# Writing out the batch loop of a perceiver's cross attention, with a separate instruction order for each engine

## The chip, the cores and the metric

The kernel runs on one core of a Trainium2 chip. The metric is the device time of one execution, in microseconds (us). A core has five engines that run side by side, each through its own list of instructions, and that meet only through semaphores: PE (TensorE, the matrix engine; its weight loads are shown apart as PEld), DVE (VectorE), ACT (ScalarE), POOL (GpSimd) and SP (SyncE, which here only starts transfers). PE writes into PSUM, eight banks of 128 partitions by 512 float32 columns; ACT and DVE read the banks; POOL works on the on-chip memory alone.

## The reference

`reference()` is a network of two layers on a small latent array `x` (16 batches, 64 tokens, 128 features) and a long context `ctx` (16 batches, 1601 tokens, 128 features). Each of its steps normalizes `x` and adds a result: cross attention to the context with 16 heads of 8 features, self attention, a mixture of experts; then a second cross block with linear attention, a sparse self attention and a quantized feed-forward with a convolution. Only the parts that read the context are touched here:

```python
# layer 0: softmax attention of 64 queries to 1601 keys, for each of 16 batches and 16 heads
q = (x @ Wq + bq);  k = (context @ Wk + bk);  v = (context @ Wv + bv)      # heads of 8
attn = softmax(einsum('bhld,bhsd->bhls', q, k) / sqrt(8), axis=-1)
out = einsum('bhls,bhsd->bhld', attn, v).reshape(b, l, E) @ Wp + bp
# layer 1: linear attention; its keys come from the same context
K = einsum('bsq,hqd->bhsd', mem, Wk2);  A = einsum('bhsd,bhse->bhde', softmax(K / 2, axis=-1), V)
```

## The kernel before, in words

The inputs are in three packed constant tables and the context itself. A short opening normalizes `x`, makes the queries and the first batch's keys and values. Then comes the context loop over the 16 batches, and after it a long rest with everything that works on the latent array alone.

Within the context loop the work of a batch is cut into items, each with a letter and a number, and every engine has its share of each item. On PE:

- T0 to T3: transposes of the batch's context (13 tiles of 128 tokens, the last of 65) into a bank. ACT copies the bank to `ctxT` (L430), of which there is one buffer.
- K0 to K3: the keys, 512 tokens at a time (K3: 65 tokens). DVE adds the bias on the way to `kT` (L468), two buffers; POOL casts them to bf16 into `kTb` (L509, L510), one buffer.
- V0 to V6: values of layer 0 and keys of layer 1 together, two tiles of tokens at a time. ACT copies both (L445, L446).
- M0 to M31: bf16 scores, 400 columns each, of which only the largest per row is wanted: DVE takes the maximum of the bank (L474). They give softmax its shift. M0 needs `Qzb`, the queries in blocks that POOL writes (L504), one buffer, and the cast keys.
- D0: turns the 32 maxima (L367); DVE makes the shift `NM` of it (L482).
- S0 to S6: float32 scores of two tiles of tokens, minus the shift, into four fixed banks (0 to 3). ACT takes the exponential of all four in one instruction (L437), which frees them for the next S.
- P0 to P6: the exponentials times the values, into bank 4. After P6 ACT copies bank 4 out (item E, L454).
- G0: the softmax of the layer-1 keys times the raw context (26 matmuls, L408). Its softmax is X on DVE (maximum, L486), a subtraction on POOL (L515), Y on ACT (exponential, L457), four sums on POOL (L525), Z on DVE (reciprocal, L490), a product on POOL (L531). G0's end lets SP load the context of the batch after next into the same raw buffer (L544), of which there are two.
- F0, for two batches at once: row sums of the attention spread over rows (L417); DVE takes reciprocals and multiplies (L493, L495).

T, K, V, M, D, G and F rotate through banks 5, 6 and 7. Before PE writes such a bank it waits until the item that held it three places earlier was read (T_evac, K_evac, V_evac, m_reduced, r_ready and so on). One table, `ORDER` (L267 to L275), gives the order of the items, and every engine walks through it and takes those it has a share in; only POOL has a fixed order of its own. In one pass through the table the maxima are those of batch b+1 while the scores and products are those of batch b; T0 belongs to batch b+2 and S0 to b+1. The loop's body holds two passes, and `Fori` runs it seven times; one more pass for batch 14 follows, and a closing part does the rest of batch 15 together with the start of the later work. Inside the body the values of waits depend on the loop's counter, so PE, ACT and DVE have register instructions between their others.

Of the kernel before, what the change touches and what calls it, by code (L numbers as in the profile page):

```python
# [47 lines left out]
def perceiver_kernel(nc, ctx_in, early_in, late_in, vecs_in, out):  # L48
    with ExitStack() as stack:
# [275 lines left out]
        def pe_context(pe, b, par, looped=False):  # L325

            held = {}
            for it in spun:
                if it[0] != "F" and (looped or 0 <= batch_of(it, b - 1) < NB):
                    held[BANKS[it]] = [(it[0], int(it[1:]), batch_of(it, b - 1))]  # L330
            if par == 0:
                held[BANKS["F0"]].append(("F", 0, b - 1))
            for it, kind, i, m, mpar in items(b, par, looped):
                if kind in ROTATES:
                    for k, j, mm in held.get(BANKS[it], []):

                        pe.wait_ge(s[EVAC[k]], evac_value(k, j, mm))
                    held[BANKS[it]] = [(kind, i, m)]
                pe_item(pe, kind, i, m, mpar, bank(it) if kind in ROTATES else None, looped)
# [1553 lines left out]
```

## Time and profile before

| what | value |
|---|---|
| median of 3 runs (lowest, highest) | 1051.94 us (1048.9, 1060.26) |
| the profiled execution's own time | 1059.3 us |
| its span, first to last instruction | 1057.5 us |
| mean granted TensorE clock over the span | 0.902 of full speed |
| busy: PE, PEld, DVE, ACT, POOL | 87%, 57%, 55%, 41%, 25% |
| instructions executed | 25,774 |

The busy share of an engine is averaged over the opening (to about 36 us), the context loop (to about 625 us) and the rest. PE's ends are modelled, so a busy PE need not be working at its peak. In the timeline rows of the section below, a row's first number is the start in us, the second the time from the first start to the last end of the merged instructions, and the bracket at the end the idle time of the engine ahead of it and what ended it; `issue` means that the engine waited for nothing that the profile shows. The difference between the starts of two rows in sequence is what an item costs its engine.

### The profile page before, as it was taken

The page shows a single profiled execution, that of the slowest core. Times are in us where ns is not written, and L with a number is a line of the kernel's source. Part 1 is how long each engine was busy: PE and PEld are TensorE (multiplying, and loading weights), DVE is VectorE, ACT ScalarE, POOL GpSimd, SP SyncE. Part 2 cuts the span into 40 slices and gives each one's busy share as a digit, 9 for nine tenths or more (in the row PEclk, how much of TensorE's full clock was granted, in tenths as well). Part 3 has the DMA queues.
Part 4 walks back from the last instruction along what each step waited for, and adds up shares of the span by engine and source line. Part 5 has one row for each costly group of instructions (what it writes and reads, how often), then busy time and mean ns, then how long its engine had stood idle before and what let it go on. Part 6 is the DMA issues. An engine that isn't in the chain of part 4 may idle for free.

```text
span 1057.5 us, 25774 instructions
## 1 busy us (share of the span) xinstructions
PE 917.9 (87%) x10743; PEld 605.6 (57%) x10743; DVE 578.0 (55%) x1101; ACT 438.1 (41%) x605; POOL 268.1 (25%) x305
## 2 busy tenths in 40 slices
PE   8899899899899899899899999697899669878854
PEld 5466566566566566566566566464644458645643
DVE  4756556455555555556556663526368543344386
ACT  3454555454455454555455554323210112232343
POOL 4243243243233243243243433103000000111000
PEclk9899999899999999999999999858689888777865
DMA  7000000010010010000000000000000000000000
GB/s 293 1 33 7 29 33 17 18 33 4 31 33 2 33 33 3 32 33 16 20 33 18 17 1 2 2 2 1 2 0 1 1 1 1 1 1 1 2 1 20
DMA packets 4382, 21.44 MB, mean 20 GB/s; under 512 B 672, under 2 KB 1712, under 8 KB 4144
## 3 DMA queue, kind: packets, MB, share of 16 engines
q1 hardware_dynamic: 4272, 19.72, 5.1%
q8 instruction: 100, 1.64, 0.6%
q14 instruction: 10, 0.08, 0.0%
HBM read 19.19 MB, written 0.52 MB: 19 GB/s over the span
## 4 chain that ended last, share of the span: by engine, by line
PE 72%; DVE 14%; issue 7%; ACT 6%; POOL 1%; DVEq 0%; ACTq 0%; POOLq 0%
PE PS L399 10%; PE PS L353 9%; PE PS L386 8%; PE PS L363 7%; PE PS L408 4%; PE PS L347 4%; PE PS L220 3%; DVE mx L474 3%; PE PS L381 3%; PE PS L669 2%; PE PS L322 2%; ACT arena L729 2%; PE PS L1008 2%; PE PS L859 2%; PE PS L658 2%
## 5 line engine op out<-in xcount | busy, mean ns | idle before, releaser
L474 DVE TENSOR_REDUCE mx<-PS 128x1 f32<-128x400 f32 (+1 forms) x480 | 249.4, 567 | 142.7 <-PE PS L363 142.7
L437 ACT ACTIVATE arena<-PS 128x2048 f32<-128x2048 f32 (+1 forms) x112 | 196.6, 1756 | 132.2 <-PE PS L386 132.2
L363 PE MATMUL PS<-kTb,Qzb 32*128 32x400 bf16 (+1 forms) x480 | 107.1, 336 | 14.5 <-DVE mx L474 8.1
L353 PE MATMUL PS<-early,arena 128*128 128x256 f32 (+1 forms) x416 | 118.8, 405 | 0.7
L386 PE MATMUL PS<-Qz,kT 32*128 32x256 f32 (+1 forms) x1664 | 115.7, 379 | 0.0
L399 PE MATMUL PS<-arena 128*32 128x192 f32 (+3 forms) x3328 | 114.4, 276 | 0.1
L399 PEld LDWEIGHTS PS<-arena 128*32 128x32 f32 (+1 forms) x3328 | 82.5, 110 | 38.9 <-issue 23.6
L263 POOL TENSOR_TENSOR rstd<-rstd,vecs 128x4 f32<-128x4 f32 x22 | 22.7, 1032 | 277.2 <-DVE rstd L250 277.2
L386 PEld LDWEIGHTS PS<-Qz,kT 32*128 32x128 f32 (+1 forms) x1664 | 87.6, 184 | 4.4
L353 PEld LDWEIGHTS PS<-early,arena 128*128 128x128 f32 (+1 forms) x416 | 68.1, 185 | 35.6 <-issue 20.5
L468 DVE TENSOR_SCALAR kT<-PS,vecs 128x512 f32<-128x512 f32 (+1 forms) x60 | 38.0, 632 | 78.7 <-PE PS L347 78.7
L363 PEld LDWEIGHTS PS<-kTb,Qzb 32*128 32x128 bf16 x480 | 33.6, 91 | 74.3 <-DVE mx L474 51.1
L445 ACT ACTIVATE arena<-PS 128x256 f32<-128x256 f32 (+1 forms) x112 | 41.0, 366 | 74.1 <-PE PS L353 74.1
L347 PE MATMUL PS<-arena,early 128*128 128x512 f32 (+1 forms) x128 | 63.7, 582 | 5.9 <-ACT arena L430 4.9
L525 POOL TENSOR_TENSOR arena<-arena 128x832 f32<-128x832 f32 (+2 forms) x48 | 56.6, 1179 | 32.4 <-ACT arena L457 29.9
L504 POOL TENSOR_TENSOR Qzb<-qT,vecs 128x256 bf16<-128x256 f32 x16 | 9.9, 617 | 204.6 <-DVE NM L482 203.4
L430 ACT ACTIVATE arena<-PS 128x512 f32<-128x512 f32 x64 | 31.5, 504 | 58.1 <-PE PS L322 58.1
L322 PE MATMUL PS<-early,arena 128*128 128x128 f32 (+1 forms) x208 | 38.2, 302 | 19.9 <-issue 17.8
L515 POOL TENSOR_TENSOR arena<-arena,KM 128x1664 f32<-128x1664 f32 x16 | 48.5, 3029 | 20.5 <-DVE KM L486 20.5
L531 POOL TENSOR_TENSOR arena<-arena,KS 128x1664 f32<-128x1664 f32 x16 | 48.4, 3027 | 18.9 <-DVE KS L490 18.9
L322 PEld LDWEIGHTS PS<-early,arena 128*128 128x128 f32 (+1 forms) x208 | 26.5, 153 | 41.4 <-issue 34.3
L408 PEld LDWEIGHTS PS<-arena 128*128 128x128 f32 (+1 forms) x416 | 48.9, 192 | 1.1 <-issue 0.3
(294 smaller groups left out, 1338.2 us busy)
## 6 DMA issues: line engine op xcount, KB each, us to landing
arena<-ctx_in SPq DMA_DIRECT2D x16, 768.0 KB
late<-late_in SPq DMA_DIRECT2D x1, 4941.0 KB, 17.9
early<-early_in SPq DMA_DIRECT2D x1, 960.0 KB, 4.7
arena<-ctx_in SPq DMA_DIRECT2D x16, 32.5 KB
out<-arena SPq DMA_DIRECT2D x2, 256.0 KB, 2.0
vecs<-vecs_in SPq DMA_DIRECT2D x1, 35.5 KB, 4.5
```

Source lines behind the costliest of these rows:

```text
L322: mm = pe.transpose(J[:, (t % 4) * P:(t % 4) * P + r], raw[par][0:r, t, :], ident[0:r, 0:r])
L347: pe.matmul(J[:, 0:c.stop - c.start], W["x0_Wk"], ctxT[:, c], start=True, stop=True)\
L353: mm = pe.matmul(J[0:r, (t % 2) * 256:(t % 2) * 256 + 256], ctxT[:, t * P:t * P + r], W["x0_WvK2"], start=True, stop=True)
L363: pe.matmul(J[:, 0:c.stop - c.start], Qzb[h, 2 * pair:2 * pair + 2, :], kTb[h, c], start=True, stop=True).then_inc(s["m_done"], 1)
L386: mm = pe.matmul(PS[0:r, g, (t % 2) * 256:(t % 2) * 256 + 256], kT[mpar][h, t * P:t * P + r], Qz[mpar][h, :, :], start=False, stop=True, s ...
L399: mm = pe.matmul(PV[32 * g:32 * g + 32, c0:c1], VK[mpar][0:r, t, 40 * g + w0:40 * g + w0 + 32], p[0:r, g, (t % 2) * 256 + c0:(t % 2) * 256 ...
L408: mm = pe.matmul(J[:, 0:P], raw[mpar][0:r, t, :], K2[mpar][0:r, t, :], start=(t == 0), stop=(t == CT - 1))
L437: act.activation(PR[(mpar + i) % 2][0:r, :, 0:256 * len(ts)], PS[0:r, 0:4, 0:256 * len(ts)], ACT.Exp).then_inc(s["exp_done"], 1)
L474: dve.tensor_reduce(mx[:, g, pair, chunk:chunk + 1], J[:, 0:c.stop - c.start], AX_X, ALU.max)\
L515: pool.tensor_tensor(k2, k2, spread_k2(KM), ALU.subtract).then_inc(s["k2_centred"], 1)
L525: pool.tensor_tensor(new, half[:, :, :, 0:n], half[:, :, :, n:2 * n], ALU.add).then_inc(s["k2_sum"], 1)
L531: pool.tensor_tensor(k2, k2, spread_k2(KS), ALU.mult).then_inc(s["sk_ready"], 1)
```

## The change

The one table and the loop are replaced by a table for each engine, and the loop is written out: every engine's program now holds the instructions of all 16 batches in a line, with fixed numbers in the waits. `+1` behind an item means that it belongs to the batch after b, `+2` to the one after that; B is a cast of keys on POOL, Q the two writes of query blocks, C, U and R the subtraction, the sums and the product.

```diff
-        ORDER = """
-            T1 K0 T2 K1
-            S1 K2 M0 M1 P0 M2 M3 T3 M4 M5
-            S2 Y0 M6 M7 K3 M8 M9 P1 M10 M11 V0 M12 M13
-            S3 M14 M15 V1 M16 M17 Z0 P2 M18 M19 V2
-            S4 M20 M21 V3 M22 M23 P3 M24 M25 V4 G0
-            S5 M26 M27 V5 P4 M28 M29 V6 M30 M31
-            S6 P5 D0 P6 E0 T0 S0 X0 F0
-            """.split()
-        AHEAD = {"T0": 2, "S0": 1}
+        PE_ORDER = """
+            V0+1 K1+1 K2+1 M2+1 M3+1 S1 M4+1 M5+1 P0 M6+1 M7+1 V1+1 M8+1 M9+1 S2 M10+1 M11+1 P1 V2+1 M12+1 M13+1
+            P2 M14+1 M15+1 S3 M16+1 M17+1 G0 V3+1 M18+1 M19+1 S4 M20+1 M21+1 P3 M22+1 M23+1 V4+1 V5+1 K3+1 V6+1
+            T0+2 M24+1 M25+1 S5 M26+1 M27+1 P4 M28+1 M29+1 T1+2 S6 M30+1 M31+1 P5 P6 D0+1 K0+2 T2+2 T3+2 S0+1
+            M0+2 M1+2 F0
+            """
+        ACT_ORDER = """
+            V0+1 Y0 S1 V1+1 S2 V2+1 S3 G0 V3+1 S4 V4+1 V5+1 V6+1 T0+2 S5 T1+2 S6 E0 T2+2 T3+2 S0+1
+            """
+        DVE_ORDER = """
+            F0+-1 K1+1 K2+1 M2+1 M3+1 M4+1 M5+1 M6+1 M7+1 M8+1 M9+1 M10+1 Z0 M11+1 M12+1 M13+1 M14+1 M15+1 M16+1
...
+            K0+2 X0+1 M0+2 M1+2
+            """
+        POOL_ORDER = """
+            B1+1 U0 B2+1 R0 B3+1 Q0+2 Q1+2 B0+2 C0+1
+            """
...
+        spun = [it for it in sequence(PE_ORDER) if it[0] in ROTATES]
+        BANKS = {it: PS[:, 5 + k % 3, :] for k, it in enumerate(spun)}
+        BEFORE = {it: old for old, it in zip(spun, spun[3:])}
...
+        def pe_context(pe):
+            for it in sequence(PE_ORDER):
+                if it in BEFORE:
+                    kind, i, m = BEFORE[it]
+                    pe.wait_ge(s[EVAC[kind]], evac_value(kind, i, m))
+                pe_item(pe, *it, BANKS.get(it))
...
-            with pe.Fori(0, n_loop - 1, 2) as bb:
-                pe_context(pe, bb, 0, True)
-                pe_context(pe, bb + 1, 1, True)
-            pe_context(pe, NB - 2, 0)
+            pe_context(pe)
...
-            with sp.Fori(0, n_loop - 1, 2) as bb:
-                for par in range(2):
-                    sp.wait_ge(s["G_done"], bb + par + 1)
-                    load_ctx(sp, bb + par + 2, par)
+            for n in range(2, NB):
+                sp.wait_ge(s["G_done"], n - 1)
+                load_ctx(sp, n, n % 2)
```

The same replacement is made for ACT, DVE and POOL. The buffers, the number of banks, the arithmetic and the code after the context loop stay as they were, but for POOL's subtraction of the last batch, which moves from the closing part to the end of the table.

Three places are shown as the instruction lists have them (a line of dots stands for the further instructions of an item and for register instructions). First PE at the seam between two batches, from the turned maxima (L367; L361 in the change) on. Before:

```order
L367 MATMUL PS<-ident_b,Mx 128x128 [waits max_ready]
L399 MATMUL PS<-arena 32x192 [waits exp_done]
...
L322 MATMUL PS<-early,arena 128x128 [waits raw_in0]
...
L381 MATMUL PS<-NM,ones_b 128x512 [waits exp_done,K_evac,q_blocks]
...
L386 MATMUL PS<-Qz,kT 128x256 x8
...
L322 MATMUL PS<-early,arena 128x128 [waits T_evac]
...
L347 MATMUL PS<-arena,early 128x512 [waits T_evac,m_reduced]
L322 MATMUL PS<-early,arena 128x128 [waits r_ready]
...
L347 MATMUL PS<-arena,early 128x512 [waits T_evac]
```

The change, with the same items on the lines 361 (D), 341 (K), 324 (T), 375 and 380 (S), 357 (M) and 347 (V):

```order
L361 MATMUL PS<-ident_b,Mx 128x128 [waits max_ready,T_evac]
L341 MATMUL PS<-arena,early 128x512 [waits T_evac,m_reduced]
L324 MATMUL PS<-early,arena 128x128 [waits m_reduced]
...
L324 MATMUL PS<-early,arena 128x65 [waits r_ready]
L375 MATMUL PS<-NM,ones_b 128x512 [waits K_evac,exp_done,q_blocks,r_ready]
...
L380 MATMUL PS<-Qz,kT 128x256 x8
L357 MATMUL PS<-kTb,Qzb 128x401 [waits q_blocks,kb_ready,K_evac]
...
L347 MATMUL PS<-early,arena 128x256 [waits T_evac]
```

The transposes T0 and T1 have left the seam (they stand ahead of D, in the batch before), T3 comes before the first maxima instead of among them, and K0 no longer stands right behind the transposes it reads.

Second, PE among the maxima of the first two chunks of columns. Before:

```order
L363 MATMUL PS<-kTb,Qzb 128x401 [waits m_reduced]
...
L322 MATMUL PS<-early,arena 128x65 [waits m_reduced]
...
L381 MATMUL PS<-NM,ones_b 128x512 [waits exp_done]
...
L386 MATMUL PS<-Qz,kT 128x256 x8
...
L363 MATMUL PS<-kTb,Qzb 128x401 [waits T_evac]
...
L347 MATMUL PS<-arena,early 128x65 [waits T_evac,m_reduced]
...
L363 MATMUL PS<-kTb,Qzb 128x400 [waits kb_ready,m_reduced]
...
L399 MATMUL PS<-arena 32x192 [waits exp_done]
```

The change:

```order
L393 MATMUL PS<-arena 32x192 [waits o_evac,V_evac,exp_done]
...
L357 MATMUL PS<-kTb,Qzb 128x401 [waits m_reduced] x2
L347 MATMUL PS<-early,arena 128x256 [waits T_evac,m_reduced]
...
L357 MATMUL PS<-kTb,Qzb 128x400 [waits kb_ready,m_reduced]
L357 MATMUL PS<-kTb,Qzb 128x400 [waits m_reduced]
L375 MATMUL PS<-NM,ones_b 128x512 [waits exp_done]
...
L380 MATMUL PS<-Qz,kT 128x256 x8
```

Where the short T3 and K3 parted two pairs of maxima, a whole V, S or P now parts every two pairs.

Third, ACT at the start of a batch. Before:

```order
L430 ACTIVATE arena<-PS 128x512 [waits T_done]
...
L437 ACTIVATE arena<-PS 128x2048 [waits score_done]
...
L430 ACTIVATE arena<-PS 128x65 [waits T_done]
...
L437 ACTIVATE arena<-PS 128x2048 [waits pv_done]
L457 ACTIVATE arena<-arena 128x1664 [waits k2_centred]
```

The change (L432 is the exponential of S, L440 and L441 the copies of V, L452 is Y):

```order
L432 ACTIVATE arena<-PS 128x2048 [waits score_done]
L440 ACTIVATE arena<-PS 128x2x4x32 [waits V_done]
L441 ACTIVATE arena<-PS 128x256
L452 ACTIVATE arena<-arena 128x1664 [waits k2_centred]
L432 ACTIVATE arena<-PS 128x2048 [waits pv_done,score_done]
```

Y stood behind the exponentials of S1 and S2; it now stands behind that of S0 and ahead of that of S1.

## Rows read from the trace of the kernel before

**Rows 1.** The page's part on busy time, share of the span and instructions.
```profile
PE 917.9 (87%) x10743; PEld 605.6 (57%) x10743; DVE 578.0 (55%) x1101; ACT 438.1 (41%) x605; POOL 268.1 (25%) x305
```

**Rows 2.** Stretches from D to D: us, busy time per engine (count), clock, DMA share, GB/s.
```profile
35.59:73.70 38.11, 36.46 (x426) 23.42 (x426) 21.94 (x40) 19.25 (x26) 13.77 (x16) 0.92 0.07 23
110.73:152.03 41.30, 36.88 (x517) 24.41 (x511) 23.18 (x42) 20.52 (x29) 13.77 (x16) 1.00 0.07 22
152.03:188.99 36.96, 35.07 (x452) 22.64 (x447) 21.93 (x40) 20.30 (x29) 13.72 (x16) 1.00 0.08 24
188.99:232.80 43.81, 39.73 (x515) 25.82 (x511) 23.18 (x42) 20.51 (x29) 13.77 (x16) 0.92 0.07 21
```

**Rows 3.** Instructions reading Mx: count, shortest/median/longest ns, first and last start.
```profile
L367 PE MATMUL PS<-ident_b,Mx x16: 229/229/264, 35.6 to 624.6; 128*128 128x128 bf16 x16
```

**Rows 4.** Waits in 36 to 640 us: total us, times, longest.
```profile
PE PS L322 <- issue: 17.8, 6, 3.3
```

**Rows 5.** Timeline of PE at two seams where the loop's body starts again.
```profile
113.25 1.96 PE L417 MATMUL PS<-E,Sel 128*32 128x128 f32 x64
118.50 0.65 PE L322 MATMUL PS<-early,arena 128*128 128x128 f32 x4 [3.29 <-issue]
...
277.21 0.91 PE L322 MATMUL PS<-early,arena 128*128 128x128 f32 x4 [2.97 <-issue]
277.91 1.91 PE L347 MATMUL PS<-arena,early 128*128 128x512 f32 x2
```

**Rows 6.** Timeline of PE in a batch inside the body.
```profile
237.98 1.10 PE L347 MATMUL PS<-arena,early 128*128 128x512 f32 x2 [0.70 <-ACT arena L430]
...
242.54 0.45 PE L363 MATMUL PS<-kTb,Qzb 32*128 32x401 bf16 x2
243.13 0.28 PE L322 MATMUL PS<-early,arena 65*128 65x65 f32 x1
243.61 0.82 PE L363 MATMUL PS<-kTb,Qzb 32*128 32x401 bf16 x2 [0.21 <-DVE mx L474]
244.10 0.55 PE L381 MATMUL PS<-NM,ones_b 32*128 32x512 bf16 x4
...
245.19 0.33 PE L363 MATMUL PS<-kTb,Qzb 32*128 32x401 bf16 x2
245.45 0.43 PE L347 MATMUL PS<-arena,early 128*128 128x65 f32 x2
...
247.00 1.08 PE L399 MATMUL PS<-arena 128*32 128x192 f32 x32
248.01 0.34 PE L363 MATMUL PS<-kTb,Qzb 32*128 32x400 bf16 x2
248.28 1.13 PE L353 MATMUL PS<-early,arena 128*128 128x256 f32 x4
```

**Rows 7.** Timeline of DVE in the same batch.
```profile
242.03 3.02 DVE L474 TENSOR_REDUCE mx<-PS 128x1 f32<-128x401 f32 x6
```

**Rows 8.** Timeline of ACT in the same batch.
```profile
235.47 1.88 ACT L437 ACTIVATE arena<-PS 128x2048 f32<-128x2048 f32 x1 [0.63 <-PE PS L386]
237.24 1.08 ACT L430 ACTIVATE arena<-PS 128x512 f32<-128x512 f32 x2
247.35 1.58 ACT L457 ACTIVATE arena<-arena 128x1664 f32<-128x1664 f32 x1
```

**Rows 9.** Timeline of POOL in the same batch.
```profile
235.37 3.03 POOL L515 TENSOR_TENSOR arena<-arena,KM 128x1664 f32<-128x1664 f32 x1 [0.49 <-DVE KM L486]
249.02 3.70 POOL L525 TENSOR_TENSOR arena<-arena 128x832 f32<-128x832 f32 x3 [1.70 <-ACT arena L457]
```

**Rows 10.** Timeline of SP: the issue of a context load.
```profile
226.31 0.33 SPq L544 DMA_DIRECT2D arena<-ctx_in  x1
```

**Rows 11.** DMA in 222 to 240 us, 40 slices: busy share in tenths.
```profile
DMA  0000100000069599940000000100000000000000
```

**Rows 12.** The page's DMA queues: packets, MB, share of 16 engines.
```profile
q8 instruction: 100, 1.64, 0.6%
```

More of the change, by code:

```diff
@@ L266, in norm_pool, with sequence @@
             yield 0
-        ORDER = """
-            T1 K0 T2 K1
-            S1 K2 M0 M1 P0 M2 M3 T3 M4 M5
-            S2 Y0 M6 M7 K3 M8 M9 P1 M10 M11 V0 M12 M13
-            S3 M14 M15 V1 M16 M17 Z0 P2 M18 M19 V2
-            S4 M20 M21 V3 M22 M23 P3 M24 M25 V4 G0
-            S5 M26 M27 V5 P4 M28 M29 V6 M30 M31
-            S6 P5 D0 P6 E0 T0 S0 X0 F0
-            """.split()
-        AHEAD = {"T0": 2, "S0": 1}
+        PE_ORDER = """
[9 more added lines that the diff above has]
+            F0+-1 K1+1 K2+1 M2+1 M3+1 M4+1 M5+1 M6+1 M7+1 M8+1 M9+1 M10+1 Z0 M11+1 M12+1 M13+1 M14+1 M15+1 M16+1
+            M17+1 M18+1 M19+1 M20+1 M21+1 M22+1 M23+1 K3+1 M24+1 M25+1 M26+1 M27+1 M28+1 M29+1 M30+1 M31+1 D0+1
+            K0+2 X0+1 M0+2 M1+2
[3 more added lines that the diff above has]
+            """
+        OPENING = "TKVMQB"
+        def sequence(order):
+            for b in range(-2, NB - 1):
+                for token in order.split():
+                    name, _, ahead = token.partition("+")
+                    kind, i, m = name[0], int(name[1:]), b + int(ahead or 0)
+                    if m < (1 if kind in OPENING else 0) or m >= NB or (kind == "F" and m % 2 == 0):
+                        continue
+                    yield kind, i, m
         ROTATES = "TKVMDGF"
@@ L323, in pe_transposes, with pe_item @@
             mm.then_inc(s["T_done"], 1)
[L325 to L339, printed above, removed]
-        def pe_item(pe, kind, i, m, mpar, J, looped=False):
+        def pe_context(pe):
[4 more added lines that the diff above has]
+                pe_item(pe, *it, BANKS.get(it))
+        def pe_item(pe, kind, i, m, J):
+            mpar = m % 2
             if kind == "T":
@@ L531, in pool_scale, with pool_context @@
             pool.tensor_tensor(k2, k2, spread_k2(KS), ALU.mult).then_inc(s["sk_ready"], 1)
-        def pool_context(pool, b, par):
-            pool.wait_ge(s["r_ready"], b + 1)
-            pool_queries(pool, b + 1, Qzb)
-            pool_queries(pool, b + 1, Qz[1 - par])
-            pool_centre(pool, b, par)
-            for i in range(4):
-                pool_keys(pool, b + 1, 1 - par, i)
-            pool_sum(pool, b, par)
-            pool_scale(pool, b, par)
+        def pool_context(pool):
+            for kind, i, m in sequence(POOL_ORDER):
+                if kind == "Q" and i == 0:
+                    pool.wait_ge(s["max_ready"], m)
+                    pool_queries(pool, m, Qzb)
+                elif kind == "Q":
+                    pool.wait_ge(s["r_ready"], m)
+                    pool_queries(pool, m, Qz[m % 2])
+                elif kind == "B":
+                    pool_keys(pool, m, m % 2, i)
+                elif kind == "C":
+                    pool_centre(pool, m, m % 2)
+                elif kind == "U":
+                    pool_sum(pool, m, m % 2)
+                elif kind == "R":
+                    pool_scale(pool, m, m % 2)
         def load_ctx(eng, n, par):
@@ L1772, in _ @@
             pool.wait_ge(s["q_ready"], 2)
[L1773 to L1776 removed]
+            pool_context(pool)
             for f in range(2):
```

117 lines of the change are left out of this document (43 added, 74 removed).

## The prediction, made before the changed kernel was run

> **What bounds the kernel now.** I read the busy shares first: PE is busy 87% of the span, the next engine 55% [rows 1]. A share says nothing about single stages, so I went to the context loop. The matmul D stands once in every batch; its 16 starts go from 35.6 to 624.6 us [rows 3], so 15 steps from batch to batch take 589.0 us, more than half of the span. The steps alternate [rows 2]: one inside the loop's body takes 36.96 us, with PE busy 35.07 of it at clock 1.00 (the 2.4 GHz level); one that goes through the end of the body takes 41.30 or 43.81. In both DVE is busy for 22 to 23 us, ACT for 21, POOL for 14. So PE is the engine to follow, and the others matter only where PE waits for them. Then I read PE's timeline, at the seam and inside a batch, and compared what an item costs where nothing disturbs it with what it costs where it waits.
>
> **First part: the loop's return.** Every second batch has F, 1.96 us of PE (113.25 to 115.21), and behind it PE stands still: 3.29 us, 2.97 us, ended by nothing but issue [rows 5]. There are six such stops with 17.8 us in all [rows 4]. After some of them PE is slow for a while: a pair of K matmuls takes 1.91 us [rows 5] against 1.10 [rows 6], and the mean clock of that step is 0.92 instead of 1.00 [rows 2], that is, a part of it runs at 1.2 GHz after the stop. Together: 15 steps of 36.96 and seven F of 1.96 would be 554.4 + 13.7 = 568.1 us; the real 589.0 are 20.9 more. Of this the first step has 38.11 - 36.96 = 1.2 [rows 2], where PE starts slow after the opening; that stays. The six returns are left with 19.7 us, of which 17.8 is the stop. Without a loop no engine returns, so I take 19.5 off. The program that is written out must be fetched as it runs, but that is so now: 1.64 MB of instructions in 100 packets came in [rows 12], which over 25,774 executed instructions is 64 bytes each, so the body is fetched again in every round, and PE's other stretches show no such stop.
>
> The Trainium skill, Advanced Engine Details and Errata, Control Flow Timing, gives some 51 ns for an unconditional branch and 108 ns for a compare and branch. By that page six returns would cost under 1 us and this part would bring next to nothing (the sum below would end at about 1021). The rows disagree, at 2.97 and 3.29 us a stop, and the rows decide.
>
> **Second part: PE's waits inside a batch.** There are two places [rows 6].
> (a) At the seam K1 starts 0.70 us late. ACT copies T1 and T2 in one go only after the exponential of S0, which takes 1.88 us from 235.47 [rows 8], and K1 reads what T1 left. In the change T0 and T1 run in the batch before, between other items; T2 and T3 are copied ahead of S0's exponential, and K2 reads them only after S0, two maxima, V0 and K1. This wait goes: 0.70.
> (b) From 242.54 to 247.00 PE has four pairs of maxima, T3, S2 and K3: 4.46 us. An undisturbed pair costs 0.27 (248.01 to 248.28), T3 0.28, S2 1.09 (244.10 to 245.19), K3 0.43 [rows 6]: 4 x 0.27 + 0.28 + 1.09 + 0.43 = 2.88. So 1.58 is waiting, for DVE: it needs 0.50 us for a maximum (3.02 for six [rows 7]), 1.0 for a pair, and T3 and K3 are too short to cover that. In the change a V, S or P of at least 1.0 us (V 1.07, the spacing of P 1.01 from 247.00 to 248.01, S 1.09) parts every two pairs, so 1.3 us come to every pair, against 1.0 that DVE needs. Goes: 1.58.
> Both together 2.28 per batch, 34.2 over 15 batches. Each remaining item is the same instruction as before, so PE keeps about 34.7 us of work per batch and 1.96 for every F.
>
> **What is moved, and what covers it.** I followed the new order through one batch with these durations, from D at 0. K0 starts at 0.2 and DVE has its keys at about 2.0, X follows until 3.9, POOL casts the keys until 2.8; M0 comes up on PE at 3.1 (K0, T2, T3 and S0 ahead of it): covered by 0.3. POOL subtracts for 3.03 us [rows 9] until 7.0, ACT's Y takes 1.58 [rows 8] until 8.5, and only then comes the exponential of S1, 1.88, until 10.4; PE reaches S2 at about 10.7: covered by 0.3, by 2 more in a batch with F. The sums on POOL (3.70 and a short one [rows 9]) then end at 12.7, DVE's Z at 13.5; Z stands in DVE's list between M10 and M11, and PE would need that DVE is through with M11 at 14.4. The product ends at 16.6, G0 starts at 17.2. T0 needs a context load that starts when G0 ends. It lands now 3.8 us after its issue (issue at 226.31 [rows 10], last busy slice ends at 222 + 18 x 0.45 = 230.1 [rows 11]); ten items, 7.2 us, lie between. The register instructions between PE's items vanish too. No row shows their cost apart. It is bounded below by 0 and above by a quarter of what the 16 pairs cost (16 x 0.27 = 4.3, so 1 us per batch); the nearest row is the undisturbed pair [rows 6], in which such instructions already stand, so I take 0.
>
> Every cover holds, but four by 0.3 to 0.9 us, in a chain across four engines, and I can't place the starts better than 0.3. So I put waits of 0.2 us per batch back, 3 us; bounds are 0 and 1 us per batch.
>
> **The sum.** 19.5 + 34.2 - 3 = 50.7 us. The rest after the loop is not touched. Against the profiled execution's own 1059.3 us that is 1008.6; that execution stands 7.4 above the median of the three runs, which were spread over 11 us. Against the median, 1051.94 - 50.7 = **1001 us**. With the bounds (0 to 15 us put back, up to 15 gained from the register instructions, a few from the spread of runs) this case goes from 988 to 1013.
>
> **Rivals.**
> 1. *The chain lags.* ACT works its list in order: in the place of wait (a) a copy stood behind an exponential that PE did not need yet. In the change S1's exponential stands behind Y, Y behind POOL's subtraction, this behind X, and X now behind K0's keys. If that chain ends 1 to 2 us later than I reckoned, beyond its cover of 0.3, PE stops at S2 and, by Z, at the maxima behind M11, in each of 15 batches by 1 to 2 us: 15 to 30 us back, **1016 to 1031 us**. For it: the short covers. Against it: a batch with F has 2 us more. (The Trainium skill, TensorE: Matmul & The Clock Gate, in the section on the architecture of the array, states that ACT and DVE are strict first-in, first-out queues, while PE may pull weight loads ahead; wait (a) agrees.)
> 2. *Only the loop pays.* The waits move on but stay as long: DVE is as slow as before, and what it does at T3 and K3 now it does elsewhere. Then only 19.5 goes: **1032 us**. Against it: DVE has 14 us per batch free, and after the change no two pairs are closer than 1.0 us.
> 3. *The written-out program starves PE: slower.* One packet of 16.4 KB holds 257 instructions. PE executes some 960 per batch (517 matmuls and 511 weight loads in a batch with F, 452 and 447 without [rows 2]), 3.7 packets. If each packet stopped PE as a return does now, by 3 us, 11 us per batch would come: 15 x 11 = 165, less 53.7, **about 1163 us**. It decides from 53.7 / 15 / 3.7 = 1 us per packet on. Against it: the body of 1,900 instructions on PE is as long a straight stretch, and has no stop.
>
> **Chances.** Forecast 0.72, first rival 0.17, second 0.08, third 0.03. The range takes in the forecast's bounds and most of the first rival, 988 to 1024; it leaves out the second and third and some of the tails, 0.17 in all. A measurement of this kernel can tell about 1% from no change, 10.5 us. All cases but the third are faster by more than that; for waits that eat up nearly everything I keep a little: faster 0.93, same 0.04, slower 0.03.
>
> **What would show it.** Starts of D some 34.7 to 35.0 us apart, 36.7 to 37.0 with F, the 16th near 574 us; no issue stop at the seams, clock 1.00 throughout the loop; DVE's waits for PE spread evenly; no idle time of PE at K1, at T3 or K3. The first rival would show as PE idle at S2, released by ACT, or at maxima released by DVE just behind Z; the second as DVE waits on other pairs; the third as issue idle time at places with no semaphore. I am wrong if D's steps without F stay above 36 us.

## The result, and the profile after

| | before | after |
|---|---|---|
| median of the runs (lowest, highest) | 1053.56 us (1048.9, 1060.26; 4 runs) | 969.97 us (969.84, 974.87; 4 runs) |
| ratio after to before, 95% interval | | 0.9213 (0.9154 to 0.9273) |
| loop, first to last start of D, profiled execution | 589.0 us [rows 3] | 498.8 us |
| a step without F, with F | 36.96; 40.9 to 43.8 with the return [rows 2] | 32.62; 34.0 |

The kernel became 84 us faster; 51 were forecast, with 988 us as the lower end. The page of the changed kernel, its span, busy times and instruction queue:

```profile
span 968.0 us, 24113 instructions
PE 859.8 (89%) x10741; PEld 597.4 (62%) x10743; DVE 583.5 (60%) x1101; ACT 440.7 (46%) x605; POOL 267.5 (28%) x305
...
q8 instruction: 85, 1.39, 0.6%
```

PE's count of matmuls is the old one but for two missing records [rows 1], yet it is busy for 58 us less. A stretch counts as busy while at least one matmul runs by its record, and the records are as long as before: a matmul of a maximum lasts 0.34 us in both kernels. So the same matmuls overlap more. That is the first sign that an item's cost is not the length of its own instructions, and that a wait can hide in matmuls that overlap less, without idle time. The instruction queue moved less, not more [rows 12].

The starts of D, and three stretches from D to D (us; busy time of PE, PEld, DVE, ACT, POOL; granted clock; DMA): the first step, one without F and one with F.

```profile
L361 PE MATMUL PS<-ident_b,Mx x16: 229/229/230, 35.4 to 534.2; 128*128 128x128 bf16 x16
...
35.40:68.07 32.67, 32.31 (x447) 22.59 (x448) 22.31 (x40) 20.13 (x28) 13.90 (x17) 1.00 0.07 27
267.91:300.53 32.62, 32.26 (x453) 22.53 (x447) 22.30 (x40) 20.52 (x28) 13.71 (x17) 1.00 0.08 27
300.53:334.60 34.07, 33.71 (x518) 24.28 (x512) 23.46 (x42) 20.73 (x28) 13.72 (x17) 1.00 0.08 26
```

The loop gave 90.2 us back; the rest after it is unchanged (433.8 us against 432.9). The clock is 1.00, the 2.4 GHz level, in every step, the first one too, which had 0.92 before [rows 2]; the 1.2 us that this first step was to keep are gone with it. DVE, ACT and POOL work as long per step as before; PE's 35.07 have become 32.26. Nearly no wait of PE is left in the loop (waits in 36 to 570 us: total us, times, longest; two of the three stand in the last step, the one for NM just behind the last D; two shorter ones are left out):

```profile
PE PS L375 <- ACT arena L432: 0.7, 1, 0.7
PE PS L375 <- DVE NM L478: 0.5, 1, 0.5
PE PS L357 <- ACT arena L441: 0.5, 1, 0.5
```

PE's timeline around G0 shows where the shorter steps come from; the next row's start minus a row's own is what that item costs:

```profile
283.21 0.34 PE L357 MATMUL PS<-kTb,Qzb 32*128 32x400 bf16 x2
283.21 0.55 PE L375 MATMUL PS<-NM,ones_b 32*128 32x512 bf16 x4
...
284.30 0.33 PE L357 MATMUL PS<-kTb,Qzb 32*128 32x400 bf16 x2
284.69 3.17 PE L402 MATMUL PS<-arena 128*128 128x128 f32 x26
287.70 1.03 PE L347 MATMUL PS<-early,arena 128*128 128x256 f32 x4
288.66 0.34 PE L357 MATMUL PS<-kTb,Qzb 32*128 32x400 bf16 x2
288.67 0.55 PE L375 MATMUL PS<-NM,ones_b 32*128 32x512 bf16 x4
...
289.76 0.33 PE L357 MATMUL PS<-kTb,Qzb 32*128 32x400 bf16 x2
```

A pair of maxima directly ahead of an S costs 0.00 us (283.21) or 0.01 (288.66 to 288.67): the S starts with it and takes no longer (1.09, from 283.21 to 284.30 and from 288.67 to 289.76). The next pair, behind the S, costs 0.39 ahead of G0. Summed over a step without F by such differences, maxima cost 3.8 us and keys 3.0; before it was 6.0 and 3.4. The prediction had put every undisturbed pair at 0.27 [rows 6]. The Trainium skill, TensorEngine Tiling (Array Packing), Tiling Modes, states that different tiles can execute weight loads and matmuls in parallel, and that a change of the tiling mode drains the engine. The maxima and S are both `32*128` in these rows, the V, G and P around them are not, and the overlap at 288.66 agrees with the first half; no run here shows a drain by itself.

The chain of waits over four engines, from the timelines of ACT and POOL in the batch that starts with D at 267.91:

```profile
274.77 1.59 ACT L452 ACTIVATE arena<-arena 128x1664 f32<-128x1664 f32 x1 [1.53 <-POOL arena L511]
276.27 1.86 ACT L432 ACTIVATE arena<-PS 128x2048 f32<-128x2048 f32 x1
...
281.52 3.03 POOL L527 TENSOR_TENSOR arena<-arena,KS 128x1664 f32<-128x1664 f32 x1 [0.22 <-DVE KS L486]
```

Y ends 8.4 us after D, the exponential of S1 10.2, and S2 starts at 10.36 (278.27 in PE's timeline); the product ends 16.6 after D and G0 starts at 16.8. The chain arrives in time, with 0.1 to 0.2 us to spare.

### The profile page after: what moved, and what is told of

Its sections match the earlier page's. It is cut to its first block, busy times and chain, and to the rows that moved or that the text cites. A ratio compares the mean times of both kernels' runs of the same rounds, so it can differ in the third digit from the quotient of the medians.

```text
span 968.0 us, 24113 instructions
## 1 busy us (share of the span) xinstructions
PE 859.8 (89%) x10741; PEld 597.4 (62%) x10743; DVE 583.5 (60%) x1101; ACT 440.7 (46%) x605; POOL 267.5 (28%) x305
## 4 chain that ended last, share of the span: by engine, by line
PE 71%; DVE 14%; ACT 10%; issue 3%; POOL 1%; another core or an unknown queue 0%; DVEq 0%; ACTq 0%; POOLq 0%
PE PS L347 9%; PE PS L393 9%; PE PS L380 8%; PE PS L402 5%; PE PS L357 5%; PE PS L341 5%; PE PS L220 3%; ACT arena L432 3%; PE PS L672 3%; PE PS L375 2%; ACT arena L732 2%; PE PS L1011 2%; PE PS L324 2%; PE PS L661 2%; PE PS L862 2%
## 5 line engine op out<-in xcount | busy, mean ns | idle before, releaser
L432 ACT ACTIVATE arena<-PS 128x2048 f32<-128x2048 f32 (+1 forms) x112 | 196.4, 1753 | 106.1 <-PE PS L380 106.1
L380 PE MATMUL PS<-Qz,kT 32*128 32x256 f32 (+1 forms) x1664 | 120.6, 375 | 0.0
L347 PE MATMUL PS<-early,arena 128*128 128x256 f32 (+1 forms) x416 | 112.6, 396 | 0.0
L380 PEld LDWEIGHTS PS<-Qz,kT 32*128 32x128 f32 (+1 forms) x1664 | 95.8, 182 | 1.4
L357 PE MATMUL PS<-kTb,Qzb 32*128 32x400 bf16 (+1 forms) x480 | 89.8, 334 | 0.8 <-ACT arena L441 0.5
L347 PEld LDWEIGHTS PS<-early,arena 128*128 128x128 f32 (+1 forms) x416 | 69.5, 185 | 16.7 <-DVE mx L470 5.4
L440 ACT ACTIVATE arena<-PS 128x256 f32<-128x256 f32 (+1 forms) x112 | 41.1, 367 | 45.6 <-PE PS L347 45.0
L521 POOL TENSOR_TENSOR arena<-arena 128x832 f32<-128x832 f32 (+2 forms) x48 | 56.9, 1185 | 12.7 <-ACT arena L452 10.2
L375 PE MATMUL PS<-NM,ones_b 32*128 32x512 bf16 (+1 forms) x448 | 54.5, 370 | 3.1 <-ACT arena L432 0.7
L505 POOL TENSOR_TENSOR idle<-vecs 128x1 f32<-128x1 f32 x64 | 12.3, 192 | 158.8 <-DVE kT L464 157.6
L341 PE MATMUL PS<-arena,early 128*128 128x512 f32 (+1 forms) x128 | 53.7, 520 | 0.0
L402 PE MATMUL PS<-arena 128*128 128x128 f32 (+1 forms) x416 | 50.7, 279 | 0.9
L732 ACT ACTIVATE arena<-PS 128x2048 f32<-128x2048 f32 x12 | 22.5, 1876 | 54.0 <-PE PS L661 54.0
```

Of the source, the lines that this page charges most:

```text
L341: pe.matmul(J[:, 0:c.stop - c.start], W["x0_Wk"], ctxT[:, c], start=True, stop=True)\
L347: mm = pe.matmul(J[0:r, (t % 2) * 256:(t % 2) * 256 + 256], ctxT[:, t * P:t * P + r], W["x0_WvK2"], start=True, stop=True)
L357: pe.matmul(J[:, 0:c.stop - c.start], Qzb[h, 2 * pair:2 * pair + 2, :], kTb[h, c], start=True, stop=True).then_inc(s["m_done"], 1)
L375: pe.matmul(PS[0:r, g, 0:256 * len(ts)].rearrange("p (t c) -> p t c", c=256), ones_b[h, 0:r], minus, start=True, stop=False, skip_group_ch ...
L380: mm = pe.matmul(PS[0:r, g, (t % 2) * 256:(t % 2) * 256 + 256], kT[mpar][h, t * P:t * P + r], Qz[mpar][h, :, :], start=False, stop=True, s ...
L402: mm = pe.matmul(J[:, 0:P], raw[mpar][0:r, t, :], K2[mpar][0:r, t, :], start=(t == 0), stop=(t == CT - 1))
```

## The experiments

The first theory, A: what an item costs PE depends on the item beside it (its neighbours); the new order took away about 2.3 us of waits a step, as forecast, and about 2 more through neighbours. Rivals: register instructions between PE's items had cost the rest (B at first), or the rest too was waiting that groups of matmuls hide. Ratios are to runs of the kernel before. Steps are compared rather than whole times where a few us matter: the intervals of ratios between 0.913 and 0.93 overlap that of the changed kernel, and in the profiled executions the first D stands at 35.2 to 36.1 us in some kernels and at 39.6 to 40.1 in others, though none changes the opening.

### The old order, written out

```diff
         PE_ORDER = """
-            V0+1 K1+1 K2+1 M2+1 M3+1 S1 M4+1 M5+1 P0 M6+1 M7+1 V1+1 M8+1 M9+1 S2 M10+1 M11+1 P1 V2+1 M12+1 M13+1
+            T1+1 K0+1 T2+1 K1+1 S1 K2+1 M0+1 M1+1 P0 M2+1 M3+1 T3+1 M4+1 M5+1
...
```

ACT, DVE and POOL get the old sequence too; POOL's query blocks wait for `r_ready` instead of `max_ready`.

> The old order of items on all engines, written out without a loop (banks rotate without the break at the seam). Theory A (what an item costs PE depends on its neighbours, so the extra gain came with the new order): only the six returns go; a step from D to D without F stays at 36.9 to 37.0 us, with F 38.9; about 1035 us. Theory B (the register instructions of the loop's body slowed PE, so the extra gain came with the writing out): steps fall by 2 us to about 35.0, with F 36.9; about 1005 us.

Measured: 1031.76 us, ratio 0.9774 (0.9708 to 0.9841). The steps from D to D take 36.84 us without F and 37.96 with F.

So without register instructions a step is shorter by only 0.12 us (36.96 to 36.84), and theory B fell. The loop itself gives 27.8 us (589.0 to 561.2), the order the other 62.4. Most of the 27.8 came from the six steps with the return, which are 2.9 to 5.9 us shorter, 25.2 in all; the last step with F gave 1.0 and the first one 0.55. An F adds only 1.12 us to a step, not its own 1.9: behind F the wait of K1 for ACT is gone. The trace of before has this wait in seven of its 15 steps, none of them with F (waits in 36 to 620 us):

```profile
PE PS L347 <- ACT arena L430: 4.9, 7, 0.7
```

### The new order in a loop

```diff
-            for it in sequence(PE_ORDER):
...
-                pe_item(pe, *it, BANKS.get(it))
...
+            with eng.Fori(0, 11, 2) as bb:
+                for it in sequence(order, 2, 4):
+                    item(Looped(eng), it, (it[0], it[1], Late(it[2], 1, bb)))
```

PE, ACT and DVE walk two passes of the table in a loop; the first and last passes stay written out.

> The new order, but batches 2 to 13 in a loop of two batches per round on PE, ACT and DVE, with waits against registers as before and five returns; POOL and SP stay written out. Theory A: a step without a return stays at 32.6 us and only the five returns come back, at 3.2 us each as before: about 986 us. Theory B: 2 us more for each of 12 batches as well, steps of 34.6: about 1010 us.

Measured: 1003.13 us, ratio 0.9486 (0.9424 to 0.9549). Inside the loop, steps without F and without the return take 32.61 to 32.63 us, as when written out: once more no price for register instructions. Steps with the return take 39.5 to 40.7 instead of 34.0, 5.5 to 6.7 us more for each of five returns. PE's largest wait, and a step with a return:

```profile
PE PS L395 <- issue: 18.0, 5, 4.0
...
171.84:211.32 39.48, 35.53 (x517) 25.29 (x511) 23.46 (x42) 20.62 (x28) 13.72 (x17) 0.96 0.08 23
```

A stop is 3.6 us here (3.0 before [rows 4]), and the clock of the step falls below 1.00. The 3.2 us a return that I expected were too few for this order; what makes a return dearer here than in the old order (4.2 on average) was not separated.

### Fewer pairs ahead of S, and three ahead of S

```diff
-            V0+1 K1+1 K2+1 M2+1 M3+1 S1 M4+1 M5+1 P0 M6+1 M7+1 V1+1 M8+1 M9+1 S2 ...
+            V0+1 K1+1 K2+1 S1 M2+1 M3+1 P0 M4+1 M5+1 V1+1 M6+1 M7+1 V2+1 S2 ...
...
```

The rest of the batch follows the same rule, and ACT's list follows PE's.

> The changed kernel with the same items, written out, but every S stands right behind a K, V, P or T; no pair of maxima stands right ahead of an S (5 pairs did); pairs are still parted by at least one S, P, V or G but for one place. Theory A: a pair that now costs 0.00 to 0.16 us ahead of an S costs 0.27 elsewhere, and the S behind a V or P has to wait for its drain: 1.0 to 1.5 us per batch, steps of 33.6 to 34.1, about 985 to 992 us. Theory B: no change, 970 us.

```diff
-            V0+1 K1+1 K2+1 M2+1 M3+1 S1 M4+1 M5+1 P0 M6+1 M7+1 V1+1 M8+1 M9+1 S2 ...
+            V0+1 K1+1 K2+1 M2+1 M3+1 S1 P0 M4+1 M5+1 V1+1 M6+1 M7+1 M8+1 S2 ...
...
```

The rest follows the same rule, and DVE's list follows PE's.

> The changed kernel with three maxima ahead of S2, S3, S4 and S5 and fewer elsewhere. Theory A: about four more maxima per batch run for nearly nothing, 0.5 us per batch less if DVE keeps up with three in a row: steps of 32.1, about 962 us. Theory B: no change, 970 us; slower if DVE does not keep up.

Measured: 1030.63 us for the first (ratio 0.9742, 0.9675 to 0.9809; steps 36.53 and 38.02), 1003.94 for the second (0.948, 0.9411 to 0.955; steps 34.75 and 36.29). Both missed their forecast; the waits show a common reason, that a large reordering makes new ones. The largest waits in 40 to 560 us, of the first and then of the second kernel (there L354 is M, L438 and L422 ACT's copies of V and T):

```profile
PE PS L361 <- DVE Mx L474: 11.5, 13, 0.9
PE PS L357 <- DVE mx L470: 6.6, 14, 0.5
```

```profile
PE PS L354 <- ACT arena L438: 12.5, 30, 0.5
PE PS L354 <- ACT arena L422: 5.8, 14, 0.4
```

In the first, 2.1 of the 3.9 us a step are such waits; the rest has the direction of A but proves little. In the second, three maxima behind a P and ahead of an S cost 0.02 us together, but where a V or T stands ahead of them the third needs the bank that V or T has just filled.

### One pair moved by one place

```diff
-            P2 M14+1 M15+1 S3 M16+1 M17+1 G0 V3+1 M18+1 M19+1 S4 M20+1 M21+1 P3 M22+1 M23+1 V4+1 V5+1 K3+1 V6+1
+            P2 M14+1 M15+1 S3 M16+1 M17+1 G0 M18+1 M19+1 V3+1 S4 M20+1 M21+1 P3 M22+1 M23+1 V4+1 V5+1 K3+1 V6+1
```

> The changed kernel with one edit in TensorE's order: the pair of maxima M18, M19, which stands between V3 and S4 (V3 M18 M19 S4), goes ahead of V3 (M18 M19 V3 S4). Every instruction, every helper engine's order and every wait stays; no copy and no maximum comes late by it. Theory A (what an item costs on TensorE depends on what stands beside it, and a pair of maxima is nearly free only directly ahead of a product S): the pair costs about 0.26 to 0.5 us more and S4, now behind a V, up to 0.16 us, so a step without F goes from 32.62 to between 32.9 and 33.1 us, and the kernel from 970 to between 975 and 977.5 us. Rival B (an item costs the same wherever it stands, and the steps are shorter only because waits went): 970 us, steps of 32.6.

Measured: 978.56 us (977.35 to 980.41, 6 runs), ratio 0.923 (0.9192 to 0.9269). PE's timeline at the place:

```profile
289.07 3.17 PE L402 MATMUL PS<-arena 128*128 128x128 f32 x26
292.17 0.34 PE L357 MATMUL PS<-kTb,Qzb 32*128 32x400 bf16 x2
292.61 1.13 PE L347 MATMUL PS<-early,arena 128*128 128x256 f32 x4
293.67 0.39 PE L375 MATMUL PS<-NM,ones_b 32*128 32x512 bf16 x4
```

From G0 to S4 it takes 4.60 us; in the changed kernel the same three items take 3.98 (284.69 to 288.67). The pair costs 0.44 instead of 0.01, and G and V 0.1 more each. Steps became 33.26 and 34.63, 0.64 longer without F and with it. But the edit was not as clean as I had written: V3 now takes the bank of G0, and ACT's copy of G0 ends just before V3 starts:

```profile
292.27 0.28 ACT L445 ACTIVATE GT<-PS 128x128 f32<-128x128 f32 x1 [1.34 <-PE PS L402]
```

Other pairs ahead of a V cost 0.27 here, so some 0.17 of the 0.64 is this hidden wait and 0.47 the neighbours, an estimate, inside the 0.26 to 0.5 that A expected for the pair. The step is above the 33.1 that A allowed, by about this wait. Rival B has 0.

### T1 alone moved ahead, in the old order

```diff
-            T1+1 K0+1 T2+1 K1+1 S1 K2+1 M0+1 M1+1 P0 M2+1 M3+1 T3+1 M4+1 M5+1
+            K0+1 T2+1 K1+1 S1 K2+1 M0+1 M1+1 P0 M2+1 M3+1 T3+1 M4+1 M5+1
...
-            S6 P5 D0+1 P6 T0+2 S0+1 F0
+            S6 P5 D0+1 P6 T0+2 T1+2 S0+1 F0
...
```

The edit is against the old order written out; ACT's list is changed alike.

> The order of the kernel before, written out (that alone gave 1031.8 us, steps of 36.84 without F and 37.96 with F), with one move: the second transpose group T1 and its copy on ScalarE stand ahead of the last products S0 instead of behind them. Theory A (the 0.70 us for which the keys K1 wait is the copy of T1 behind the exponential of S0, and F hides this wait where it stands): a step without F becomes about 36.15 us, one with F stays near 37.9, together 8 times 0.7: about 1026 us. Rival: the wait comes back elsewhere (K0's copy, or the exponential of S0 that now starts later holds S1): 1030 us or more, steps of 36.7 or more.

Measured: 1024.58 us, ratio 0.966 (0.9607 to 0.9712); steps 35.95 and 38.0. The wait of 0.70 is gone and 0.2 with it, in steps without F alone, as expected.

### Maxima over half the columns, in the old order and in the new

```diff
-  dve.tensor_reduce(mx[:, g, pair, chunk:chunk + 1], J[:, 0:c.stop - c.start], AX_X, ALU.max)
+  dve.tensor_reduce(mx[:, g, pair, chunk:chunk + 1], J[:, 0:(c.stop - c.start) // 2], AX_X, ALU.max)
```

> The order of the kernel before, written out (1031.8 us alone; steps of 36.84 us without F and 37.96 with F), with one change: VectorE's maximum reads half the columns of each bank (200 of 400), so its 0.57 us become about 0.33; the output is then another. TensorE's own work and its order stay. Theory A (of the 4.2 us that the new order took from a step, 2.3 were waits, 0.70 of them for ScalarE and about 1.6 for VectorE, and 1.9 are neighbours): the 1.6 us go at the most, a step without F becomes 35.2 to 35.6 us and the kernel 1007 to 1013 us. Rival W (all of what I call neighbours is waiting for VectorE that the records hide inside groups of matmuls): a step falls to about 33.5 us, the kernel to about 980 us.

> The changed kernel with VectorE's maxima over half the columns (200 of 400; the output is then another), TensorE's order and work as they are. Theory A (what is left of waiting for VectorE is the difference between steps without and with F in the items V0, K1 K2, M12 M13, 0.5 us, and some 0.2 behind S1): a step without F goes from 32.62 to between 31.9 and 32.2 us, one with F from 34.0 to between 33.7 and 34.0: 962 to 967 us. Rival: VectorE holds TensorE in no place (970 us), or in every pair that costs over 0.1 us, which would give steps of 30 us and about 930 us.

The edit is made in the old order written out and in the changed kernel.

Measured, old order: 1008.68 us, ratio 0.9523 (0.949 to 0.9556), steps 35.35 and 36.47. New order: 966.66 us, ratio 0.913 (0.9098 to 0.9162), steps 32.57 and 33.52. A maximum took 0.358 us instead of 0.567. The old order came out as A expected; in the new one the whole time did, but not the steps: without F they gained less than expected, with F more. PE in the old order, among the first maxima, in a step where the rows of before had groups of 0.82 us [rows 6]:

```profile
229.04 0.34 PE L357 MATMUL PS<-kTb,Qzb 32*128 32x401 bf16 x2
229.31 0.28 PE L324 MATMUL PS<-early,arena 65*128 65x65 f32 x1
229.83 0.61 PE L357 MATMUL PS<-kTb,Qzb 32*128 32x401 bf16 x2 [0.25 <-DVE mx L470]
```

Waiting for DVE was worth at least 1.49 us of the old step, with F and without; most of it was never shown as idle time, but inside groups (0.59 and 0.48 us for two pairs became 0.27 and 0.28). It was not all: with the faster maxima on both sides, steps with F still differ by 2.95 us (36.47 to 33.52), of which only 0.46 are recorded idle time of PE in the old order. That leaves 2.5 us for neighbours and for waits that are still hidden. The rival that called all of it waiting, with steps of 33.5 in the old order, fell. Row differences summed by item over one step with F:

| us per step with F | M | K | S | V | P | D | T | G | F | idle |
|---|---|---|---|---|---|---|---|---|---|---|
| old order, half the columns | 4.29 | 3.58 | 7.55 | 6.87 | 6.82 | 0.17 | 1.84 | 3.00 | 1.89 | 0.46 |
| new order, half the columns | 3.07 | 2.91 | 7.29 | 6.63 | 6.68 | 0.07 | 1.97 | 3.01 | 1.89 | 0 |

In the new order eleven pairs cost 0.26 to 0.31 us here and the five directly ahead of an S 0.00 to 0.06. In the old order three pairs stand directly ahead of an S (0.27, 0.01 and 0.11), so two more such places make only some 0.5 of the maxima's 1.2. Of the keys' 0.67 some 0.4 are K3, which in the new order stands between two V and costs 0.17, and in the old one 0.58 between two pairs of maxima. PE in the changed kernel:

```profile
293.13 0.33 PE L341 MATMUL PS<-arena,early 128*128 128x65 f32 x2
293.30 0.60 PE L347 MATMUL PS<-early,arena 128*65 128x256 f32 x2
```

The old order's row is not free of waits. Two weight loads of maxima there, one of the pair ahead of S2 and one of the pair behind K3, still wait for DVE:

```profile
266.58 0.09 PEld L357 LDWEIGHTS PS<-kTb,Qzb 32*128 32x128 bf16 x1 [0.18 <-DVE mx L470]
268.52 0.09 PEld L357 LDWEIGHTS PS<-kTb,Qzb 32*128 32x128 bf16 x1 [0.28 <-DVE mx L470]
```

These two pairs cost 0.27 and 0.54 us (0.01 and 0.27 where nothing waits), K3 0.58 (0.43 at its best [rows 6]), the pairs ahead of V6 and S6 0.38 and 0.11, and two P 0.07 and 0.12 more than the rest. So up to 1.1 of the 2.5 us may still be waiting, and neighbours make 1.4 to 2.5 us a step, an estimate from these rows.

In the new order steps without F hardly gained. PE's timeline in such a step:

```profile
148.58 0.40 PE L375 MATMUL PS<-NM,ones_b 32*128 32x512 bf16 x4 [0.16 <-ACT arena L432]
...
155.09 3.14 PE L402 MATMUL PS<-arena 128*128 128x128 f32 x26 [0.27 <-POOL arena L527]
```

With DVE quicker, S2 waits for the exponential of S1 and G0 for POOL's product: the chain, hidden with 0.1 to 0.2 us to spare, is the next bound. In steps with F, where it has 1.5 us more, the 0.5 us came.

### POOL's subtraction 1.2 us later

```diff
                 elif kind == "C":
+                    pool.wait_ge(s["k2_max"], m + 1)
...
+                    for k in range(2):
+                        pool.tensor_copy(spare[:, k, :], xT[:, 0:HALF]).then_inc(s["spared"], 1)
                     pool_centre(pool, m, m % 2)
```

> The changed kernel with two extra casts of 128x512 on GpSimd (0.61 us each by the trace of the changed kernel) between the end of the wait for the column maxima and the subtraction of the context softmax, so that this subtraction, ScalarE's exponential of the context keys, the exponential of S1 and the sums all come 1.2 us later. Theory A (the chain is covered, but by 0.14 us only where no F stands in the step, and by about 1.5 us where F does): a step without F becomes about 33.7 us (TensorE waits about 1.1 us ahead of S2), one with F stays at 34.0, together 8 times 1.1, about 8.5 us: 978 to 980 us. Rival C (the chain has more room than the trace seems to show, or the product on GpSimd that G0 needs is what is late too): 970 us if there is more room; over 982 us if steps with F become longer as well.

Measured: 985.64 us (977.49 to 988.94), ratio 0.9279 (0.9217 to 0.9341). The steps are 33.73 without F and 34.01 with F, as theory A had them (33.7 and 34.0). The whole time is 6 to 8 us above the forecast; in the profiled execution the first D stands at 40.1 instead of 35.4, 4.7 us later, and what follows the loop takes 3.5 more. PE at S2 in a step without F:

```profile
288.48 0.40 PE L376 MATMUL PS<-NM,ones_b 32*128 32x512 bf16 x4 [0.71 <-ACT arena L433]
```

### Three orders that were to be better

Three maxima behind a product:

```diff
-            V0+1 K1+1 K2+1 M2+1 M3+1 S1 M4+1 M5+1 P0 M6+1 M7+1 V1+1 M8+1 M9+1 S2 M10+1 M11+1 P1 V2+1 M12+1 M13+1
+            V0+1 K1+1 K2+1 M2+1 M3+1 S1 M4+1 M5+1 V1+1 P0 M6+1 M7+1 M8+1 S2 M9+1 M10+1 V2+1 P1 M11+1 M12+1 M13+1 S3
...
```

> The changed kernel with another order on TensorE, followed by ScalarE and VectorE: each product S stands directly behind a weighted sum P and three maxima (P M M M S), with a pair of maxima and one V between S and the next P, so that a copy of V on ScalarE has at least 2 us until the third maximum takes its bank. 22 of 32 maxima stand directly ahead of an S (10 in the changed kernel). Theory A (maxima cost 0.00 to 0.1 us there, 0.26 to 0.5 elsewhere; no new wait): the maxima of a batch go from 3.8 to between 2.3 and 2.8 us, a step without F from 32.62 to between 31.4 and 31.9, the kernel from 970 to between 951 and 959 us. Rival B (cost does not depend on place): 970 us. Rival D (three maxima in a row bring waits for VectorE or for the copies of V, as they did in the kernel with three ahead of S): 968 us or more, with idle time of TensorE behind VectorE or ScalarE of over 1 us a step.

A pair behind a product:

```diff
-            V0+1 K1+1 K2+1 M2+1 M3+1 S1 M4+1 M5+1 P0 M6+1 M7+1 V1+1 M8+1 M9+1 S2 M10+1 M11+1 P1 V2+1 M12+1 M13+1
+            V0+1 K1+1 K2+1 M2+1 M3+1 S1 M4+1 M5+1 V1+1 P0 M6+1 M7+1 S2 M8+1 M9+1 V2+1 P1 M10+1 M11+1 S3
...
```

> The changed kernel in an order where every product S but S0 stands directly behind a pair of maxima that follows a weighted sum P or the keys (P M M S M M V), six such pairs a batch instead of five, and never three maxima in a row. Theory A: five to six pairs at 0.00 to 0.06 us, ten at about 0.3: the maxima of a step without F go from 3.8 to between 3.1 and 3.4 us, the step from 32.62 to between 31.9 and 32.3: 960 to 966 us. Rival D (the V behind a pair that follows S needs the bank of the maximum ahead of S, and VectorE, 0.57 us a maximum, has not reduced it yet: the pair behind S then takes 0.5 us or more): no gain, 970 us or up to 978.

Two pairs moved:

```diff
-            V0+1 K1+1 K2+1 M2+1 M3+1 S1 M4+1 M5+1 P0 M6+1 M7+1 V1+1 M8+1 M9+1 S2 M10+1 M11+1 P1 V2+1 M12+1 M13+1
+            V0+1 K1+1 K2+1 M2+1 M3+1 S1 M4+1 M5+1 P0 M6+1 M7+1 V1+1 M8+1 M9+1 S2 M10+1 M11+1 P1 M12+1 M13+1 V2+1
...
-            T0+2 M24+1 M25+1 S5 M26+1 M27+1 P4 M28+1 M29+1 T1+2 S6 M30+1 M31+1 P5 P6 D0+1 K0+2 T2+2 T3+2 S0+1
+            T0+2 M24+1 M25+1 S5 M26+1 M27+1 P4 T1+2 M28+1 M29+1 S6 M30+1 M31+1 P5 P6 D0+1 K0+2 T2+2 T3+2 S0+1
```

> The changed kernel with two pairs of maxima moved in TensorE's order, all else as it is: M28 M29 go from ahead of the transposes T1 to between T1 and S6, which had no pair directly ahead of it; M12 M13 go from behind V2 (where the step without F pays 0.50 us for them, the step with F 0.28) to ahead of it. Theory A (an item's cost depends on its neighbours): the pair ahead of S6 falls from 0.28 to at most 0.06 us, M12 M13 from 0.50 to about 0.27 us without F: 0.2 to 0.45 us less a step, 3 to 6 us in all: 964 to 967 us. Rival B (place does not matter, or S6 takes up what the pair gives): 970 us.

ACT's list follows PE's in the first two, DVE's too.

Measured: 1012.82 us (ratio 0.955, 0.9506 to 0.9594; steps 35.41, 36.77), 1020.42 us (0.9647, 0.9615 to 0.9678; steps 35.8, 37.4) and 984.67 us (0.9291, 0.9257 to 0.9325; steps 33.40, 34.65). All three have longer steps than the changed kernel; the second and the third are slower than either of their theories said. Most of the pairs that were to be free are; the price appears elsewhere. The first kernel, PE and then DVE, in a step without F:

```profile
167.84 0.34 PE L355 MATMUL PS<-kTb,Qzb 32*128 32x400 bf16 x3
167.85 0.55 PE L373 MATMUL PS<-NM,ones_b 32*128 32x512 bf16 x4
...
168.94 0.72 PE L355 MATMUL PS<-kTb,Qzb 32*128 32x400 bf16 x2
169.80 1.13 PE L345 MATMUL PS<-early,arena 128*128 128x256 f32 x4
...
168.21 2.50 DVE L468 TENSOR_REDUCE mx<-PS 128x1 f32<-128x400 f32 x5 [3.87 <-PE PS L355]
```

Three maxima start with the S, at 0.01 us (in steps with F all five such groups cost 0.01 to 0.05, without F three of them 0.5 to 0.7). But DVE needs 0.50 us for each from 168.21 on. The second maximum of the next pair needs the second bank, the V the third, free at about 169.7: the pair takes 0.86 us (168.94 to 169.80), and no idle time is shown. A burst that PE swallows for nothing is paid back at DVE's pace.

The second kernel's waits in 36 to 600 us have the same cause at V and, at the end of the batch, at D:

```profile
PE PS L359 <- DVE Mx L472: 12.9, 15, 0.9
PE PS L345 <- DVE mx L468: 10.7, 15, 0.7
```

The third kernel, DVE and PE around V2, then ACT and PE around S6:

```profile
290.40 0.80 DVE L486 RECIPROCAL KS<-KS 128x104 f32<-128x104 f32 x1 [0.28 <-POOL KS L521]
291.69 1.13 PE L347 MATMUL PS<-early,arena 128*128 128x256 f32 x4 [0.95 <-DVE mx L470]
...
273.28 1.88 ACT L432 ACTIVATE arena<-PS 128x2048 f32<-128x2048 f32 x1 [0.80 <-PE PS L380]
275.21 0.30 PE L375 MATMUL PS<-NM,ones_b 32*65 32x256 bf16 x4
```

V2, now behind M12 and M13, needs the bank of M11. DVE takes M11 only after Z (290.40), and Z waits for POOL's sums: 0.94 us in a step without F, 0.57 in one with F. And S6 starts right at the end of the exponential of S5 (273.28 + 1.88 = 275.16), so the pair put ahead of it saves nothing. The forecasts reckoned mainly with neighbours, and too little with the banks, with DVE's own list and with ACT's exponential.

## Why the forecast was too small, point by point

- **Loop's return, 19.5 us: right in kind, too small by 8.3.** Written out, the old order's loop lost 27.8 us, 25.2 of it in the six steps with the return, 4.2 each and not 3.3. The forecast let a step with F cost 36.96 + 1.96 us without its return; it costs 37.96, as F's own work hides the wait of K1. The Trainium skill, Advanced Engine Details and Errata, Control Flow Timing, gives some 108 ns for a compare and branch; the new loop's stops differ from it as the old one's do, at 3.6 us each (18.0 over 5), and the measurement decides.
- **Wait (a), 0.70 in every step: right in kind, too often counted.** It brought 0.89 in the eight steps without F and nothing in the seven with F: 7 us and not 10.5. That it is missing behind F stood in the trace of before.
- **Wait (b), 1.58: the number agrees in part by luck.** Faster maxima took 1.49 us from the old step, but only 0.90 of it in the stretch that the forecast summed (4.46 became 3.56); the other 0.59 came from pairs elsewhere, at 0.42 to 0.48 us each, that the forecast held for undisturbed.
- **Waits put back, 3 us: too few.** Steps without F cost 0.5 us more than those with F in V0, K1 with K2, and M12 with M13, eight times; faster maxima took another 0.48 from the new steps with F. If that holds in all 15, some 11 us are put back, an estimate, hidden inside groups. The covers of the chain were worked out to 0.3 us (S2 at 10.7 after D, in truth 10.36; product at 16.6, in truth 16.6), and they hold by 0.1 to 0.2.
- **Register instructions, 0: right** to 0.12 us a step, by two kernels.
- **"Each remaining item is the same instruction as before, so PE keeps about 34.7 us of work per batch": this step failed.** It is 32.62, with waits still in it. The same instruction has another price beside another neighbour, and items outside the two places held waits that no row shows as idle. The order was to bring 31.2 us (34.2 less 3) and brought 62.4. With maxima over half the columns on both sides it brings 43.5 (the loops take 538.6 and 495.1 us), so 18.9 were waiting for DVE, less what was put back; 7 are (a). The 36.5 left are 2.4 us a step, in line with the 2.5 above, of which up to 1.1 can still be waiting: neighbours make some 21 to 37 us of the 62.4, and this split stays open. The pair moved by one place shows about 0.47 us a step of it by itself. The trace of before had it: one pair, behind a V and directly ahead of an S, cost 0.16 us. PE in the kernel before:

```profile
249.35 0.49 PE L363 MATMUL PS<-kTb,Qzb 32*128 32x400 bf16 x2
249.51 0.55 PE L381 MATMUL PS<-NM,ones_b 32*128 32x512 bf16 x4
```

I took one "undisturbed" pair, 0.27 us, as the price of all. In the new order it is that of eleven of sixteen.

- **Rivals.** The chain does not lag (first rival): S2 was in time, and when POOL was made 1.2 us late, only steps without F paid, 1.1 each. The second fell with the 62.4 us of the order. The third fell with 85 instruction packets and no issue stop in the loop.

## What to carry to other kernels

An item on PE had no price of its own here: take it by pair, from the rows where it stands ahead of this or that neighbour, and reckon the new order with those prices. A group of merged matmuls that is longer than its twin elsewhere may hold a hidden wait; the rows of the weight loads (PEld) can name whom it waits for, and a faster reader, or half its data, shows a lower bound of it. In the changed order most places were held by something (a bank, another engine's list, one exponential), so move one pair at a time and look who waits. And a term that comes out right in sum is to be checked in the rows it was taken from.

## What was not expected of the hardware

- A pair of 400-column matmuls on 32 rows cost 0.00 to 0.06 us directly ahead of an item of the same tile shape, and 0.26 to 0.31 us elsewhere, where no wait is hidden in it; three of them cost 0.01 to 0.05 us ahead of it.
- A loop's return cost 5.5 to 6.7 us in the new order against 2.9 to 5.9 in the old, partly through a lower granted clock in that step (0.96 and less).
- The opening, the same in all kernels, lasts 35.2 to 36.1 us or 39.6 to 40.1 in the profiled executions. Its cause was not looked for and stays open.
